# Scaling the gathered expert rows on ScalarE, and adding them on VectorE in two wide instructions

## The chip, the cores and the metric

The kernel runs on one core of a Trainium2 chip. A core has TensorE (matmuls; PE in the profile, PEld for its weight loads), VectorE (DVE), ScalarE (ACT), GpSimd (POOL) and SyncE (SP), which issues most DMAs. Each engine works through its own list of instructions in order; semaphores hold one engine until another has come far enough. The metric is the device time of one execution in microseconds (us), as the median of several runs.

## What is computed

Two batches of 2048 tokens with 128 features go through four residual blocks, all in 32-bit floats: a chunked linear attention with decay, a mixture of experts, a rotating cumulative sum ("rotor"), and the same mixture of experts again. The change touches the end of each mixture:

```python
x = x + _L0_attn_a_ref(_layernorm(x), W_write, W_read, W_beta, decay)
x = x + _L0_ffn_ref(_layernorm(x), gate_w, dense_1_w, dense_1_b, dense_2_w, dense_2_b)
x = x + _L0_attn_b_ref(_layernorm(x), Wk, Wv, Wo, freqs)
x = x + _L0_ffn_ref(_layernorm(x), gate_w, dense_1_w, dense_1_b, dense_2_w, dense_2_b)

# _L0_ffn_ref, 8 experts, TOP_K = 2
weights, sel = jax.lax.top_k(xf @ gate_w, k=2)
weights = softmax(weights)
h = swiglu(einsum('ecd,td->tec', dense_1_w, xf) + dense_1_b)
y = einsum('edf,tef->ted', dense_2_w, h) + dense_2_b
out = einsum('tkd,tk->td', take_along_axis(y, sel[:, :, None], axis=1), weights)
```

For each token the outputs of its two experts are taken, each is multiplied by its weight, and both are added to the residual stream.

## The kernel before

The tokens lie as 32 tiles of 128 rows. Four tiles are a group, so there are 8 groups a layer and 16 over the two mixtures; groups 0 to 7 belong to the first and 8 to 15 to the second. The residual stream `xres` stays in SBUF. After the attention's scan (up to about 385 us) everything else is one long schedule.

A mixture is worked off in stages of two or three groups: seven in all, of 12 to 16 pairs of blocks, 92 pairs together. A block is 128 rows that go to one expert. For each stage VectorE chooses the two experts of each token and computes where its row goes (`choose`, `place_rows`). GpSimd writes the normalized rows to their places in HBM with indirect DMAs (`scatter`, L843). SyncE loads pairs of blocks back (`xb`). TensorE and the others compute the experts. SyncE stores the results (`yd<-ysb`). GpSimd gathers, for each tile and each of the two experts, 128 result rows into `yg` with an indirect DMA (L913): eight DMAs a group, into one of two buffers. VectorE adds them to `xres`, multiplied by the weight in `wsel` (L1978): eight instructions of 128x128 a group. Behind a group's add come, in the first mixture, the rotor's parts (`rotor_stat`, `rotor_rows`, ..., `rotor_add`) and the routing of the second mixture (`route_...`); in the second, the store to `out_dram` (L710). The gather of a group waits until the add two groups earlier has freed its buffer.

One pair z takes these steps. TensorE turns its rows (L1472), ScalarE copies them as `hi` (L1204), and VectorE makes the remainder `lo` (L2023). TensorE multiplies by the first weights (`up`, L1488 to L1490). ScalarE applies the gelu (`gs`, L1211, two halves), VectorE clips the other half (`vact`, L2030) and multiplies (`hmid`, L2034). TensorE turns the product (L1499), ScalarE copies it (`hmt`, L1218), TensorE multiplies by the second weights (L1514, L1515), and ScalarE copies the result (`ysb`, L1224). The steps of neighbouring pairs interleave: at its place z TensorE does up(z), the turning of pair z-1 and the down product of z-2.
- up(z+1) waits for lo(z+1) and for the clip of pair z, which frees its PSUM bank.
- The turning of z waits for hmt(z-1), the down product for ysb of the pair before.

All other parts are put between these steps by the table `PLAN`, written out by hand: it gives for each half place ("slot") 2z or 2z+1 a list of parts, and each engine runs those that concern it at that place. In the pair's order of each engine slot 2z lies here:
- VectorE: lo(z+1), slot 2z, clip and hmid of z, slot 2z+1.
- ScalarE: hi(z+1), gs(z), slot 2z, hmt(z-1), ysb(z-2), slot 2z+1.

The adds of groups 0 to 15 stand in slots 44, 50, 72, 74, 96, 118, 133, 140, 176, 178, 200, 206, 214, 219, 240 and 249. Those of groups 6, 7, 13 and 15 are odd. Slots 96, 133 and 140 lie between stages, where there are no pairs, and 240 and 249 behind the last pair.

## Time and profile before

| | us |
|---|---|
| Median of three runs | 862.98 |
| Lowest and highest | 860.92, 865.35 |
| Profiled execution, device time | 864.8 |
| its span, first to last instruction | 863.1 |
| TensorE busy | 627.8 |
| VectorE busy | 568.1 |
| GpSimd busy | 462.7 |
| ScalarE busy | 406.5 |
| Mean granted TensorE clock | 0.782 of full |

The views are the page of one execution (busy times, the chain of work that ended last), lists of groups of instructions and of waits, and the timeline, which shows instructions in order of time. In the timeline a number in brackets is the idle time of that engine before the instruction, with what ended it.

### The profile page before, as it was taken

The page shows a single profiled execution, that of the slowest core. Times are in us where ns is not written, and L with a number is a line of the kernel's source. Part 1 is how long each engine was busy: PE and PEld are TensorE (multiplying, and loading weights), DVE is VectorE, ACT ScalarE, POOL GpSimd, SP SyncE. Part 2 cuts the span into 40 slices and gives each one's busy share as a digit, 9 for nine tenths or more (in the row PEclk, how much of TensorE's full clock was granted, in tenths as well). Part 3 has the DMA queues.
Part 4 walks back from the last instruction along what each step waited for, and adds up shares of the span by engine and source line. Part 5 has one row for each costly group of instructions (what it writes and reads, how often), then busy time and mean ns, then how long its engine had stood idle before and what let it go on. Part 6 is the DMA issues. An engine that isn't in the chain of part 4 may idle for free.

```text
span 863.1 us, 28058 instructions
## 1 busy us (share of the span) xinstructions
PE 627.8 (73%) x11001; PEld 535.7 (62%) x11001; DVE 568.1 (66%) x1592; ACT 406.5 (47%) x969; POOL 462.7 (54%) x475
## 2 busy tenths in 40 slices
PE   0764557767777878777999699966983697998940
PEld 0763446656666767656888578854772476877830
DVE  4899997353333565756676488875977595955722
ACT  3829446842323332534656355633551445554520
POOL 3499084127423266446757607667356576276624
PEclk9775756655676666757999799995995699998985
DMA  6244300000000000011334324322221232334512
GB/s 203 61 146 122 98 3 4 5 3 4 5 5 4 5 5 10 23 63 43 105 101 137 81 70 110 97 69 80 80 63 49 62 108 78 107 117 124 137 55 61
DMA packets 81809, 58.35 MB, mean 68 GB/s; under 512 B 9996, under 2 KB 76306, under 8 KB 81428
## 3 DMA queue, kind: packets, MB, share of 16 engines
q1 hardware_dynamic: 69652, 36.35, 14.8%
q0 software_dynamic: 8192, 16.79, 6.4%
q10 hardware_dynamic: 3840, 3.42, 1.3%
q8 instruction: 94, 1.54, 0.7%
q14 instruction: 31, 0.25, 0.1%
HBM read 28.22 MB, written 28.31 MB: 65 GB/s over the span
## 4 chain that ended last, share of the span: by engine, by line
PE 31%; POOL 25%; DVE 21%; issue 15%; DMA 5%; ACT 3%; POOLq 0%; SPq 0%; DVEq 0%; ACTq 0%
POOL xs L843 12%; PE quad L1245 11%; POOL yg L913 8%; PE bank L1245 4%; PE quad L1514 3%; DMA xc<-in_L_attn_a_out_dram 2%; DVE att L1668 2%; PE bank L1440 2%; PE quad L1488 2%; DVE xres L1978 2%; DVE sq L1667 2%; PE bank L1329 2%; POOL products L783 2%; PE quad L1490 2%; PE quad L1489 2%
## 5 line engine op out<-in xcount | busy, mean ns | idle before, releaser
L913 POOL DMA_INDIRECT yg<-yd,idx x128 | 128.1, 1001 | 91.9 <-DMA yd<-ysb 39.8
L843 POOL DMA_INDIRECT xs<-hrow,idx x128 | 131.4, 1027 | 39.1 <-issue 35.9
L1211 ACT ACTIVATE gs<-quad 128x256 f32<-128x256 f32 x184 | 70.2, 384 | 87.4 <-PE quad L1490 87.3
L1488 PE MATMUL quad<-w_hi,hi 128*128 x184 | 84.4, 459 | 36.6 <-DVE vact L2030 28.2
L1514 PE MATMUL quad<-w2t,hmt 128*128 x736 | 110.1, 286 | 0.6 <-ACT ysb L1224 0.6
L1514 PEld LDWEIGHTS quad<-w2t,hmt 128*128 128x128 f32 x736 | 99.3, 196 | 0.9 <-issue 0.8
L1900 DVE STREAM_TRANSPOSE state<-quad 128x64 f32<-128x64 f32 x128 | 31.9, 249 | 92.9 <-PE quad L1245 92.0
L2030 DVE TENSOR_SCALAR vact<-quad 128x256 f32<-128x256 f32 x184 | 72.7, 419 | 24.1 <-ACT gs L1211 23.1
L1245 PE MATMUL quad<-step,state 32*32 32x48 f32 x2048 | 66.8, 254 | 14.3 <-issue 9.5
L1490 PE MATMUL quad<-w_hi,lo 128*128 x184 | 75.7, 412 | 0.0
L1489 PE MATMUL quad<-w_lo,hi 128*128 x184 | 75.2, 408 | 0.0
L1245 PE MATMUL quad<-pkx,ex_u 32*32 32x48 f32 x2048 | 65.7, 251 | 8.5 <-issue 6.9
L1488 PEld LDWEIGHTS quad<-w_hi,hi 128*128 128x128 f32 x184 | 36.1, 196 | 53.1 <-issue 47.9
L2023 DVE TENSOR_TENSOR lo<-bank,hi 128x256 fp32r<-128x256 f32 x92 | 38.8, 421 | 44.5 <-ACT hi L1204 43.9
L2034 DVE SCALAR_TENSOR_TENSOR hmid<-gs,vact 128x512 f32<-128x512 f32 x92 | 63.9, 694 | 3.2
L1218 ACT ACTIVATE hmt<-bank 128x512 f32<-128x512 f32 x92 | 54.8, 596 | 21.6 <-PE bank L1499 18.6
L1978 DVE SCALAR_TENSOR_TENSOR xres<-yg,wsel,xres 128x128 f32<-128x128 f32 x128 | 36.5, 347 | 39.0 <-DMA yg<-yd,idx 38.3
L1245 PEld LDWEIGHTS quad<-step,state 32*32 32x32 f32 x2048 | 44.0, 135 | 25.9 <-issue 15.9
L1224 ACT ACTIVATE ysb<-quad 128x256 f32<-128x256 f32 x92 | 35.2, 383 | 49.9 <-PE quad L1515 49.8
L1499 PE MATMUL bank<-ident,hmid 128*128 128x128 f32 x368 | 57.2, 279 | 1.9 <-DVE hmid L2034 1.9
L1245 PEld LDWEIGHTS quad<-pkx,ex_u 32*32 32x32 f32 x2048 | 50.1, 143 | 12.2 <-issue 11.7
L1515 PE MATMUL quad<-b_split,ones_r 128*128 x184 | 57.0, 310 | 0.0
(273 smaller groups left out, 1535.0 us busy)
## 6 DMA issues: line engine op xcount, KB each, us to landing
xb<-xs SPq DMA_DIRECT2D x92, 128.0 KB
yd<-ysb SPq DMA_DIRECT2D x92, 128.0 KB, 1.9
xs<-zeros SPq DMA_DIRECT2D x11, 512.0 KB, 3.6
xc<-in_L_attn_a_out_dram SPq DMA_DIRECT2D x2, 1024.0 KB
w1n<-in_L_ffn_dense_w_dram ACTq DMA_DIRECT2D x1, 2048.0 KB, 13.5
xs<-hrow,idx POOLq DMA_INDIRECT x128
yg<-yd,idx POOLq DMA_INDIRECT x128
out_dram<-xres SPq DMA_DIRECT2D x8, 256.0 KB, 2.7
```

Source lines behind the costliest of these rows:

```text
L843: pool.indirect_dma_start(xs[ROWS_AT[s]], bass.IndirectOffsetOnAxis(idx[s][:, k, t:t + 1], 0), hrow[:, tile + t, :], None).then_inc(sem(f" ...
L913: pool.indirect_dma_start(yg[c % 2][:, k, q, :], None, yd[ROWS_AT[s]][0:2 * stage_pairs(s) * P, :], bass.IndirectOffsetOnAxis(idx[s][:, k, ...
L1211: act.activation(gs[n % 2][:, k, :], bank[2 + k][:, 0:F], ACT.Gelu_apprx_sigmoid).then_inc(sem("gelu"), 1)
L1245: mm = pe.matmul(dest[q, :], stationary[q, :, :].rearrange("p k d -> p (k d)"), moving[q, :], start=start, stop=stop)
L1488: pe.matmul(bank[2 + k][:, :], hi[n % 2][:, k, :], high, start=True, stop=False)
L1489: pe.matmul(bank[2 + k][:, :], hi[n % 2][:, k, :], low, start=False, stop=False)
L1490: pe.matmul(bank[2 + k][:, :], lo[n % 2][:, k, :], high, start=False, stop=True).then_inc(sem("up"), 1)
L1499: mm = pe.transpose(bank[1][:, at:at + P], hmid[n % 2][:, k, c * P:(c + 1) * P], ident[:, :])
L1514: pe.matmul(dest, hmt[n % 2][:, k, c, :], w2_of[:, expert, c, :].rearrange("p a d -> p (a d)"), start=(c == 0), stop=False)
L1515: mm = pe.matmul(dest, ones_r[:, :], b2_split[:, expert, :].rearrange("p a d -> p (a d)"), start=False, stop=True)
L2030: dve.tensor_scalar(vact[n % 2][:, k, :], bank[2 + k][:, F:2 * F], 1 + LIMIT, 1 - LIMIT, ALU.min, ALU.max).then_inc(sem("clip"), 1)
L2034: dve.scalar_tensor_tensor(out=hmid[n % 2][:, :, :].rearrange("p k f -> p (k f)"), in0=gs[n % 2][:, :, :].rearrange("p k f -> p (k f)"), s ...
```

## The change

The weighted sum is split in two. ScalarE gets a new part `scale` in the same slot as `add` and just ahead of it: for both experts and the four tiles of a group it multiplies the gathered 128x128 rows in place in `yg` by their column of weights, eight activations with the function Copy. It waits for the gather and for the weights, and raises the semaphore `scaled`. VectorE's `add` waits for `scaled` and then adds all four tiles of each expert in one instruction of 128x512, two a group, with a wait for the first between them. The last step of the weights' computation now raises `weights`, which ScalarE reads. All slots stay as they are, for all 16 groups; the diff shows the table's lines for one of them.

```diff
-            206: [("add", 11)],
+            206: [("scale", 11), ("add", 11)],
...
+                    if part == "scale":
+                        s = stage_of_group(i)
+                        act.wait_ge(sem("weights"), s + 1)
+                        act.wait_ge(sem(f"gathered{i % 2}"), 16 * TOPK * GT * (i // 2 + 1))
+                        for k in range(TOPK):
+                            for q in range(GT):
+                                at = group_place(i) + q - stage_tiles(s)[0]
+                                ins = act.activation(yg[i % 2][:, k, q, :], yg[i % 2][:, k, q, :], ACT.Copy, scale=wsel[s][:, k, at:at + 1])
+                        ins.then_inc(sem("scaled"), 1)
...
-                    link(dve.tensor_tensor(wsel[s][:, 1, :], wsel[s][:, 0, :], odds[:, 0:n], ALU.mult))
+                    dve.tensor_tensor(wsel[s][:, 1, :], wsel[s][:, 0, :], odds[:, 0:n], ALU.mult).then_inc(sem("weights"), 1)
+                    dve.wait_ge(sem("weights"), s + 1)
...
                     if part == "add":
-                        s = stage_of_group(i)
-                        dve.wait_ge(sem(f"gathered{i % 2}"), 16 * TOPK * GT * (i // 2 + 1))
+                        dve.wait_ge(sem("scaled"), i + 1)
                         for k in range(TOPK):
-                            for q in range(GT):
-                                at = group_place(i) + q - stage_tiles(s)[0]
-                                ins = dve.scalar_tensor_tensor(out=xres[:, tile + q, :], in0=yg[i % 2][:, k, q, :], scalar=wsel[s][:, k, at:at + 1],
-                                                               in1=xres[:, tile + q, :], op0=ALU.mult, op1=ALU.add)
+                            ins = dve.tensor_tensor(here, here, yg[i % 2][:, k, :, :].rearrange("p q d -> p (q d)"), ALU.add)
                             if k == 0:
                                 link(ins)
                         ins.then_inc(sem("added"), 1)
```

ScalarE around the add of group 11 (slot 206), before: the pair's two gelus, then the copies of the two pairs ahead of it.

```order
L1204 ACTIVATE hi_171<-bank 128x256
L1211 ACTIVATE gs_162<-quad 128x256 x2
L1218 ACTIVATE hmt_169<-bank 128x512
L1224 ACTIVATE ysb_177<-quad 128x256
L1204 ACTIVATE hi_170<-bank 128x256
```

ScalarE at the same place, now (the same instructions have line numbers nine higher):

```order
L1213 ACTIVATE hi_171<-bank 128x256
L1220 ACTIVATE gs_162<-quad 128x256 x2
L1199 ACTIVATE yg_176<-yg_176,wsel_203 128x128 x8
L1227 ACTIVATE hmt_169<-bank 128x512
L1233 ACTIVATE ysb_177<-quad 128x256
L1213 ACTIVATE hi_170<-bank 128x256
```

The eight scales stand between the gelus and `hmt`, with `ysb` and the next `hi` behind.

VectorE at the same place, before and then now: the add stands ahead of the clip `vact`.

```order
L2023 TENSOR_TENSOR lo_173<-bank,hi_171 128x256
L1978 SCALAR_TENSOR_TENSOR xres<-yg_176,wsel_203,xres 128x128 x8
L2030 TENSOR_SCALAR vact_164<-quad 128x256 x2
L2034 SCALAR_TENSOR_TENSOR hmid_166<-gs_162,vact_164 128x512
L2023 TENSOR_TENSOR lo_172<-bank,hi_170 128x256
```

```order
L2029 TENSOR_TENSOR lo_173<-bank,hi_171 128x256
L1985 TENSOR_TENSOR xres<-xres,yg_176 128x512 x2
L2036 TENSOR_SCALAR vact_164<-quad 128x256 x2
L2040 SCALAR_TENSOR_TENSOR hmid_166<-gs_162,vact_164 128x512
L2029 TENSOR_TENSOR lo_172<-bank,hi_170 128x256
```

Eight instructions have become two, and nothing else has moved on VectorE. ScalarE around groups 2 and 3 (slots 72 and 74), now:

```order
L1220 ACTIVATE gs_162<-quad 128x256 x2
L1183 ACTIVATE ht_182<-quad 128x512
L1122 ACTIVATE hrow<-xres,mean,rstd 128x128 x4
L1199 ACTIVATE yg_175<-yg_175,wsel_200 128x128 x8
L1227 ACTIVATE hmt_169<-bank 128x512
L1233 ACTIVATE ysb_179<-quad 128x256
L1213 ACTIVATE hi_170<-bank 128x256
L1220 ACTIVATE gs_163<-quad 128x256 x2
L1199 ACTIVATE yg_176<-yg_176,wsel_200 128x128 x8
```

At group 2 the scales stand behind two parts of the routing (`ht`, `hrow`) that share the slot; at group 3, one pair later, directly behind the gelus. The lists of TensorE, GpSimd and SyncE hold the same instructions as before.

## Rows read from the trace of the kernel before

**Rows 1.** The page: busy us of each engine, and the last chain by engine.
```profile
PE 627.8 (73%) x11001; PEld 535.7 (62%) x11001; DVE 568.1 (66%) x1592; ACT 406.5 (47%) x969; POOL 462.7 (54%) x475
...
PE 31%; POOL 25%; DVE 21%; issue 15%; DMA 5%; ACT 3%; POOLq 0%; SPq 0%; DVEq 0%; ACTq 0%
```

**Rows 2.** Waits from 470 us on: who for whom, us in total, times, longest.
```profile
ACT gs L1211 <- PE quad L1490: 72.6, 130, 9.5
...
DVE xres L1978 <- DMA yg<-yd,idx: 38.3, 5, 18.2
...
PE quad L1488 <- DVE vact L2030: 23.6, 20, 8.3
```

**Rows 3.** Timeline at groups 1 and 11: start, us, engine, instruction, [idle before it].
```profile
495.89 0.77 ACT L1211 ACTIVATE gs<-quad 128x256 f32<-128x256 f32 x2
...
498.60 0.75 DVE L2030 TENSOR_SCALAR vact<-quad 128x256 f32<-128x256 f32 x2
...
793.36 2.30 DVE L1978 SCALAR_TENSOR_TENSOR xres<-yg,wsel,xres 128x128 f32<-128x128 f32 x8
...
793.90 0.38 ACT L1211 ACTIVATE gs<-quad 128x256 f32<-128x256 f32 x1 [0.25 <-PE quad L1490]
...
795.58 0.75 DVE L2030 TENSOR_SCALAR vact<-quad 128x256 f32<-128x256 f32 x2
...
796.25 0.49 PE L1488 MATMUL quad<-w_hi,hi 128*128 x1 [0.64 <-DVE vact L2030]
```

**Rows 4.** Timeline at groups 0, 13 and 15, the last add.
```profile
483.03 2.36 DVE L1978 SCALAR_TENSOR_TENSOR xres<-yg,wsel,xres 128x128 f32<-128x128 f32 x8 [7.52 <-DMA yg<-yd,idx]
...
817.00 0.38 ACT L1224 ACTIVATE ysb<-quad 128x256 f32<-128x256 f32 x1 [0.53 <-PE quad L1515]
...
819.74 0.42 DVE L2023 TENSOR_TENSOR lo<-bank,hi 128x256 fp32r<-128x256 f32 x1
...
856.49 2.31 DVE L1978 SCALAR_TENSOR_TENSOR xres<-yg,wsel,xres 128x128 f32<-128x128 f32 x8 [7.65 <-DMA yg<-yd,idx]
```

**Rows 5.** Timeline of VectorE in a part of the rotor: three products of 128x512.
```profile
623.72 0.68 DVE L2009 TENSOR_TENSOR vc<-trace,cos_t 128x512 f32<-128x512 f32 x1
...
624.32 0.68 DVE L2009 TENSOR_TENSOR vc<-trace,sin_t 128x512 f32<-128x512 f32 x1
...
625.04 0.69 DVE L2013 TENSOR_TENSOR retr<-vc 128x512 f32<-128x512 f32 x1
```

**Rows 6.** ScalarE: two timeline rows, then two groups (count | busy us, mean ns).
```profile
190.77 0.41 ACT L1140 ACTIVATE pkx<-pk 128x256 f32<-128x256 f32 x1
191.07 0.89 ACT L1142 ACTIVATE pkx<-pk,pair_mask 128x256 f32<-128x256 f32 x2
...
L1190 ACT ACTIVATE hrow_r<-xres,soft_mean,sumsq 128x128 f32<-128x128 f32 x32 | 13.1, 482 | 3.8 <-DVE soft_mean L1991 3.8
...
L982 ACT ACTIVATE early_w<-bank,pair_mask 128x128 f32<-128x128 f32 x32 | 10.3, 392 | 0.0
```

**Rows 7.** Timeline at group 2, group 4, and behind group 7.
```profile
541.76 1.64 ACT L1122 ACTIVATE hrow<-xres,mean,rstd 128x128 f32<-128x128 f32 x4
...
542.73 0.75 DVE L2030 TENSOR_SCALAR vact<-quad 128x256 f32<-128x256 f32 x2
...
543.59 0.50 PE L1488 MATMUL quad<-w_hi,hi 128*128 x1
...
586.30 0.57 ACT L1183 ACTIVATE ht<-quad 128x512 f32<-128x512 f32 x1
...
592.10 0.42 DVE L2023 TENSOR_TENSOR lo<-bank,hi 128x256 fp32r<-128x256 f32 x1 [2.24 <-ACT hi L1204]
...
665.44 0.16 DVE L1791 TENSOR_SCALAR var<-moments 128x4 f32<-128x4 f32 x1
...
667.58 1.04 POOL L818 TENSOR_TENSOR rstd<-var,half 128x4 f32<-128x4 f32 x1
```

**Rows 8.** Stretches: length, busy (count) of PE, PEld, DVE, ACT, POOL, granted clock.
```profile
719.00:722.50 3.50, 0.00 (x0) 0.00 (x0) 1.37 (x4) 1.21 (x4) 3.00 (x3) 1.00 0.40 112
722.50:727.70 5.20, 5.13 (x25) 4.53 (x26) 4.18 (x17) 2.36 (x7) 4.33 (x5) 0.67 0.19 50
727.70:733.00 5.30, 5.30 (x37) 4.62 (x36) 2.98 (x10) 4.29 (x12) 1.53 (x2) 1.00 0.28 74
```

More of the change, by code:

```diff
@@ L446, in build @@
             43: [("gather", (1, 0))],
-            44: [("add", 0), ("gather", (1, 1))],
+            44: [("scale", 0), ("add", 0), ("gather", (1, 1))],
             46: [("gather", (1, 2)), ("rotor_stat", 0)],
@@ L450, in build @@
             48: [("rotor_rows", 0), ("gather", (1, 3))],
-            50: [("rotor_turn", 0), ("add", 1)],
+            50: [("rotor_turn", 0), ("scale", 1), ("add", 1)],
             51: [("rotor_ht", 0)],
@@ L470, in build @@
             71: [("route_power", 9), ("route_shift", 9), ("route_turn", 8)],
-            72: [("route_ht", 8), ("route_rows", 9), ("add", 2), ("gather", (3, 3))],
+            72: [("route_ht", 8), ("route_rows", 9), ("scale", 2), ("add", 2), ("gather", (3, 3))],
             73: [("route_gates", 8), ("gather", (4, 0))],
-            74: [("route_keep", 8), ("route_turn", 9), ("add", 3), ("gather", (4, 1))],
+            74: [("route_keep", 8), ("route_turn", 9), ("scale", 3), ("add", 3), ("gather", (4, 1))],
             75: [("route_ht", 9)],
@@ L493, in build @@
             95: [("rotor_power", 3), ("rotor_shift", 3)],
-            96: [("route_turn", 10), ("rotor_rows", 3), ("add", 4)],
+            96: [("route_turn", 10), ("rotor_rows", 3), ("scale", 4), ("add", 4)],
             97: [("scatter", (3, 7))],
@@ L514, in build @@
             117: [("route_gates", 11)],
-            118: [("route_keep", 11), ("add", 5)],
+            118: [("route_keep", 11), ("scale", 5), ("add", 5)],
             119: [("rotor_out", 4), ("gather", (7, 0))],
@@ L529, in build @@
             132: [("rotor_ht", 5), ("place_rest", 4)],
-            133: [("rotor_value", 5), ("scatter", (4, 1)), ("add", 6)],
+            133: [("rotor_value", 5), ("scatter", (4, 1)), ("scale", 6), ("add", 6)],
             135: [("rotor_mul", 5), ("scatter", (4, 2))],
@@ L534, in build @@
             139: [("rotor_back", 5), ("scatter", (4, 4))],
-            140: [("add", 7)],
+            140: [("scale", 7), ("add", 7)],
             141: [("rotor_out", 5)],
@@ L568, in build @@
             175: [("route_gates", 14)],
-            176: [("route_keep", 14), ("route_turn", 15), ("add", 8)],
+            176: [("route_keep", 14), ("route_turn", 15), ("scale", 8), ("add", 8)],
             177: [("route_ht", 15)],
-            178: [("route_gates", 15), ("add", 9)],
+            178: [("route_gates", 15), ("scale", 9), ("add", 9)],
             179: [("route_keep", 15)],
@@ L587, in build @@
             198: [("gather", (10, 3))],
-            200: [("add", 10), ("gather", (11, 0))],
+            200: [("scale", 10), ("add", 10), ("gather", (11, 0))],
             201: [("gather", (11, 1))],
@@ L597, in build @@
             213: [("gather", (13, 0))],
-            214: [("add", 12), ("gather", (13, 1))],
+            214: [("scale", 12), ("add", 12), ("gather", (13, 1))],
             216: [("gather", (13, 2))],
             217: [("gather", (13, 3))],
-            219: [("add", 13)],
+            219: [("scale", 13), ("add", 13)],
             232: [("gather", (14, 0))],
@@ L605, in build @@
             238: [("gather", (14, 3))],
-            240: [("add", 14), ("gather", (15, 0))],
+            240: [("scale", 14), ("add", 14), ("gather", (15, 0))],
             243: [("gather", (15, 1))],
@@ L609, in build @@
             247: [("gather", (15, 3))],
-            249: [("add", 15)],
+            249: [("scale", 15), ("add", 15)],
         }
```

## The prediction

> **What bounds the kernel now.** I read the page first: busy times and the chain that ended last [rows 1]. No engine is full. TensorE is busy 73% of the span, VectorE 66%, ScalarE 47%, GpSimd 54%, and the chain is shared by TensorE (31%), GpSimd (25%) and VectorE (21%), with ScalarE at 3%. So the free time on ScalarE says nothing yet: what counts is where in each engine's order the new work lands.
>
> Then the lists of waits and of groups [rows 2]. ScalarE's longest wait is for the up matmuls (72.6 us from 470 us on), TensorE's is for VectorE's clip (23.6 us), and VectorE's old add waits 38.3 us for gathers, but in five of the sixteen groups only. In the other eleven the gathered rows lie ready when VectorE comes.
>
> Last the timeline around one add. Group 11 is typical [rows 3]: VectorE starts its eight multiply-adds at 793.36, just as ScalarE starts the first of the pair's two gelus (the second runs 793.90 to 794.28). The clip stands behind the add and starts at 795.58; TensorE has run dry and waits 0.64 us for it, until 796.25. Every pair of the FFN is such a ring: matmul, gelu, clip, next matmul. In the stretches with pairs TensorE is otherwise full (5.30 of 5.30 us in one such stretch, [rows 8]), so what it loses in one pair it cannot win back.
>
> **The change part by part.**
>
> Taken away: eight multiply-adds of 128x128, 2.22 us from their start to that of the next VectorE instruction (793.36 to 795.58, [rows 3]). In their place stand two adds of 128x512. That form took 0.68 us at L2009 and 0.69 at L2013; a semaphore wait lies between the two new ones as between those, which start 0.72 us apart (624.32 to 625.04), and an instruction that follows without a wait starts 0.60 behind (623.72 to 624.32) [rows 5]. So 0.72 + 0.60 = 1.32 us, and VectorE saves 0.9 us a group, 14 us of its 568.
>
> Added on ScalarE: eight scaled copies of 128x128, SBUF to SBUF, with one column of scales. No row of before is just this. The nearest is L1142, the same operation on 256 columns: two of them end 0.89 us after the first starts and one takes 0.50, so they start 0.39 to 0.40 apart, and the unscaled L1140 is followed 0.30 us after its own start, 0.10 less for no column [rows 6]. From above it is bounded by the 128x128 with columns for both scale and bias (L1190: 13.1 us for eight runs of four is 1.64 a run, less 0.48 for the last: 0.387 apart), from below by the 128x128 scaled copy out of PSUM (L982: 10.3 us for sixteen runs of two is 0.64 a run, less 0.39: 0.25 apart). I take 0.30: L1190 less the 0.10 of its second column. The block is then 7 x 0.30 + 0.39 = 2.5 us; the ends are 2.1 and 3.2.
>
> The Trainium skill (ScalarE: Activation LUTs, What ACT_TABLE_LOAD costs) gives 186 ns + 0.833 ns a column + 93 ns for each pointer operand, less 93 ns of overlap: an estimate by that page is 0.29 us apart, 2.4 us a block, and the sum below would be 27 and not 28. The page also speaks against this edit, as does the section on the TRN2 errata in VectorE: DVE Perf Modes: the price is mostly per instruction, and ScalarE gets eight small ones. No row shows it for exactly this form.
>
> Moved: the wait for the gather goes from VectorE to ScalarE, and VectorE waits for the scales. Queued behind a scale on ScalarE are hmt of the pair before, ysb of the pair before that, and hi of the next pair; behind the add, as before, the clip, hmid and lo. TensorE waits for all of these.
>
> Now group by group. An even slot puts the scale behind both gelus of its pair.
> - Groups 1, 3, 5, 8, 9, 11, 12 find ScalarE at the gelus. The new clip starts at the gelus' end + 2.5 + 1.32. For 11 that is 794.28 + 3.82 = 798.1 and not 795.58: +2.5 us. For 1 the gelus end at 495.89 + 0.77 = 496.66 and the clip comes at 500.5 and not 498.60 [rows 3]: +1.9. Read in the same way the seven give 1.9, 2.2, 2.5, 2.2, 2.6, 2.5 and 2.4: 16.3.
> - Groups 0, 10 and 15 wait for their gather, so block and adds come in full: 2.5 + 1.32 - 2.22 = 1.6 each (0 and 15 in [rows 4]). Group 15 is the last work but for the store; 4.9 in all.
> - Group 2 stands behind ht and four route rows that end at 543.4. Block to 545.9, clip at 547.2 and not 542.73. TensorE starts 0.67 us behind a clip's start (795.58 to 796.25), so at 547.85; before it came at 543.59 because of its own queue, and loses 4.25 us [rows 7].
> - Group 13, an odd slot, starts the block behind ysb at 817.4 and holds back lo: 819.74 becomes 821.2, +1.45 [rows 4].
> - Group 4 falls where the scatters set the pace (the first blocks of the next stage land at 590.93). The block starts where ht does now (586.30) and ends at 588.8, the adds at 590.2, and VectorE's statistics, the root on GpSimd and the shift follow, which take 2.8 us; lo, at 592.10, comes at about 592.95: +0.9 [rows 7].
> - Groups 6, 7 and 14: nothing. 6 delays the products behind it by 1.6 us, 7 gives 0.9 of it back (its scales are long done), and the rest goes into slack: GpSimd takes var, ready at 665.60, only at 667.58, between its scatters. 14's work takes 3.8 us in place of 2.3, out of the 7.65 us in which VectorE then waits for the last gather [rows 4, 7]. Without that cover each would cost up to 1.6.
> Sum: 16.3 + 4.9 + 4.25 + 1.45 + 0.9 = 27.8 us.
>
> TensorE's clock: behind at least 3.5 us without a matmul it fell to its lower level, 1.2 GHz, for part of the next stretch (722.5 to 727.7 at 0.67 on average, [rows 8]); the 5.13 us of work there would be 3.4 at 2.4 GHz, so 1.7 us are lost. Behind the 0.64 us at 796.25 it stayed up. Group 2's stall, 4.3 us, is like the first; the others, 2.2 to 3.1 us, lie between. I charge one such episode, 1.7 us; none and eight are the bounds.
>
> Against the profiled execution (864.8 us, of it 863.1 span) that is 864.8 + 27.8 + 1.7 = 894.3; the median of the runs is 1.8 us lower, so **892 us**.
>
> **The rivals.**
> (a) The clock falls behind every long stall. Eight episodes in place of one add 7 x 1.7 = 12 us: 904. For it: the half clock at 722.5. Against: these stalls are shorter. The Trainium skill (TensorE: Matmul & The Clock Gate, HAM oscillation) holds that waits between bursts of matmuls throw the clock back each time; the stretch from 722.5 on agrees, the one behind 796.25 doesn't.
> (b) The stalls are caught up, because the engines behind ScalarE have spare time. Then only the tail (1.6) and the delays in front of the scatters (group 4, and say a quarter of the rest) remain: 864 to 878, about 870. For it: TensorE idles 27% of the span. Against: those idle times lie in front of scatters and gathers, that start only once the delayed route work is done.
> (c) Faster: ScalarE runs ahead of VectorE and has the rows scaled before VectorE comes. Then each of the twelve exposed adds is 0.9 us shorter, 11 us: about 852. It decides at 2.5 us: ScalarE must reach its place that much before VectorE. Only group 7 has that lead, with nothing on ScalarE between its scales and those of 6; at group 11 ScalarE comes 0.9 us after VectorE (794.28 against 793.36) and not 2.5 before.
> (d) Upper bound of the copy, 3.2 us a block: 12 x 0.7 = 8 us more, 900, and with (a) 912. The lower one gives 12 x 0.4 = 5 us less, 887.
>
> **How the numbers follow.** Forecast, 878 to 900: 0.62; its lower end is the cheapest copy without a clock episode (885) less 7 us, as if a quarter of the stalls were made good, its upper end (d). (a), 900 to 906: 0.18. (b), 864 to 878: 0.12. (c), about 852: 0.04. (d) with (a), over 906: 0.04. The range from 878 to 906 holds 0.80. About 0.5% is what a measurement of this kernel can tell from no change: faster 0.04, same 0.03 (the low end of (b)), slower 0.93.
>
> **What would show it.** The scaled copies should take 0.37 to 0.40 us each, eight in 2.3 to 2.6. Behind each even add TensorE's wait for the clip at L1488 should be 2 to 3 us where it was 0.6, and VectorE should wait for ScalarE in front of most adds, some 25 to 30 us in all. The last gather should land some 28 us later, and the end stand 1.6 us further behind it. I am wrong if TensorE's waits grow by less than a microsecond a group, if the copies take 0.48 us, or if the granted clock in the stages with pairs drops by several episodes.

## The result, and the profile after

| | before | changed |
|---|---|---|
| Median | 862.05 us | 902.05 us |
| Lowest and highest of four | 860.92, 865.35 | 901.05, 902.94 |
| Ratio, with its 95% interval | | 1.0432 (1.0402 to 1.0461) |
| Profiled execution, its span | 864.8, 863.1 | 902.15, 900.2 |

The change costs 40 us. The forecast was 892; the time is 10 us above it, inside the whole range (878 to 906), but in the part of it, 900 to 906, that rival (a) had. The profiled executions differ by 37.4 us. The quotient of the two medians is 1.0464 and the recorded ratio 1.0432, so a difference of two ratios below can be some us less than that of the medians.

The changed file is longer, so lines have moved: gs is L1220 (it was L1211), hi L1213, lo L2029, vact L2036, hmid L2040, the up matmuls L1497 to L1499, the add L1985. The scaling is L1199.

The page of the changed kernel, against [rows 1]: busy times and the last chain.

```profile
PE 642.1 (71%) x11001; PEld 547.7 (61%) x11001; DVE 553.8 (62%) x1496; ACT 442.1 (49%) x1097; POOL 464.1 (52%) x475
...
PE 35%; POOL 21%; DVE 20%; issue 14%; ACT 4%; DMA 4%; POOLq 0%; SPq 0%; ACTq 0%; DVEq 0%
```

VectorE has 14.3 us less to do, as worked out. TensorE has the same 11001 matmuls, and they take 14.3 us more; the mean granted clock fell from 0.782 to 0.774. These rows are the first sign of what the forecast had too low.

Waits from 470 us on, against [rows 2]: who for whom, us in total, times, longest.

```profile
DVE xres L1985 <- ACT yg L1199: 85.8, 15, 20.7
ACT gs L1220 <- PE quad L1499: 81.6, 127, 2.8
...
PE quad L1497 <- DVE vact L2036: 46.9, 20, 9.9
...
ACT yg L1199 <- DMA yg<-yd,idx: 30.4, 4, 14.0
```

TensorE's wait for the clip has doubled, from 23.6 to 46.9 us. VectorE's wait for the add is now one for ScalarE and holds the wait for the gathers too (38.3 us before), so 47.5 us of it are new, 15 times a block and some lateness more.

The lines of the new instructions: least, median and most ns of one.

```profile
L1199 ACT ACTIVATE yg<-yg,wsel x128: 384/389/403, 482.1 to 895.6; 128x128 f32<-128x128 f32 x128
...
L1985 DVE TENSOR_TENSOR xres<-xres,yg x32: 683/692/741, 484.6 to 896.8; 128x512 f32<-128x512 f32 x32
```

The timeline at groups 1, 2 and 11 (start, us, engine, instruction, idle before it), against [rows 3, 7].

```profile
501.01 0.79 PE L1497 MATMUL quad<-w_hi,hi 128*128 x1 [2.61 <-DVE vact L2036]
501.60 0.63 PE L1498 MATMUL quad<-w_lo,hi 128*128 x1
...
550.84 0.79 PE L1497 MATMUL quad<-w_hi,hi 128*128 x1 [4.19 <-DVE vact L2036]
551.43 0.63 PE L1498 MATMUL quad<-w_lo,hi 128*128 x1
...
819.75 2.44 ACT L1199 ACTIVATE yg<-yg,wsel 128x128 f32<-128x128 f32 x8
...
822.22 1.47 DVE L1985 TENSOR_TENSOR xres<-xres,yg 128x512 f32<-128x512 f32 x2 [3.21 <-ACT yg L1199]
...
823.60 0.75 DVE L2036 TENSOR_SCALAR vact<-quad 128x256 f32<-128x256 f32 x2
...
824.27 0.49 PE L1497 MATMUL quad<-w_hi,hi 128*128 x1 [3.09 <-DVE vact L2036]
```

At group 11 a reader can follow the forecast's working: the block starts 0.10 us before the second gelu's modelled end, takes 2.44, the add comes 2.47 behind the block's start, the clip 1.38 behind the add's, and TensorE has stood still for 3.09 us where it was 0.64. At groups 1 and 2 there is something more: the matmuls behind the stall take 0.63 us each, where the same matmul takes 0.39 elsewhere.

Stretches right behind the stalls of groups 1, 2, 10 and 12: length, busy (count) of PE, PEld, DVE, ACT, POOL, granted clock.

```profile
501.01:503.74 2.73, 2.73 (x7) 2.16 (x8) 2.63 (x14) 0.38 (x1) 0.03 (x1) 0.50 0.21 60
550.84:553.56 2.72, 2.72 (x6) 2.04 (x7) 1.23 (x4) 0.38 (x1) 2.23 (x2) 0.50 0.29 83
808.88:811.60 2.72, 2.72 (x6) 2.04 (x7) 1.53 (x4) 0.38 (x1) 2.11 (x3) 0.50 0.72 202
...
841.80:844.50 2.70, 2.70 (x7) 2.02 (x8) 1.50 (x4) 0.38 (x1) 0.00 (x0) 0.51 0.66 176
```

A granted clock of 0.50 is the lower of the two levels, 1.2 GHz. Six up matmuls then take 2.9 us instead of 1.6 (501.01 to 503.94, and 817.79 to 819.44 at full clock). I counted the 552 up matmuls of the 92 pairs by their duration: over 0.55 us took 39 before, 76 in the changed kernel. The 37 more are the pairs behind the adds of groups 1, 2, 10 and 12 (six each), four of the pair behind 11, the last pair but one (six), and some elsewhere.

To see where the 37 us arose I took the start of each pair's clip in both traces, counted from the first pair's, and looked at how the distance grows. From the first clip to the start of the last hmid the stretch is 432.6 us before (394.95 to 827.58) and 470.7 after (393.85 to 864.53): 38.1 us more.

### The profile page after: what moved, and what is told of

The parts are those of the page before. It is cut to its first block, busy times and chain, and to the rows that moved or that the text cites. A ratio compares the mean times of both kernels' runs of the same rounds, so it can differ in the third digit from the quotient of the medians.

```text
span 900.2 us, 28106 instructions
## 1 busy us (share of the span) xinstructions
PE 642.1 (71%) x11001; PEld 547.7 (61%) x11001; DVE 553.8 (62%) x1496; ACT 442.1 (49%) x1097; POOL 464.1 (52%) x475
## 4 chain that ended last, share of the span: by engine, by line
PE 35%; POOL 21%; DVE 20%; issue 14%; ACT 4%; DMA 4%; POOLq 0%; SPq 0%; ACTq 0%; DVEq 0%
POOL xs L843 11%; PE quad L1254 10%; POOL yg L913 5%; PE bank L1254 4%; PE quad L1523 3%; PE quad L1497 3%; ACT yg L1199 3%; PE quad L1499 2%; PE quad L1498 2%; DVE att L1677 2%; DMA xc<-in_L_attn_a_out_dram 2%; PE bank L1449 2%; PE bank L1338 2%; DVE sq L1676 2%; PE bank L1508 2%
## 5 line engine op out<-in xcount | busy, mean ns | idle before, releaser
L1497 PE MATMUL quad<-w_hi,hi 128*128 x184 | 87.5, 476 | 57.5 <-DVE vact L2036 51.5
L1220 ACT ACTIVATE gs<-quad 128x256 f32<-128x256 f32 x184 | 70.2, 385 | 96.3 <-PE quad L1499 95.8
L1523 PE MATMUL quad<-w2t,hmt 128*128 x736 | 113.8, 292 | 0.6 <-ACT ysb L1233 0.6
L1523 PEld LDWEIGHTS quad<-w2t,hmt 128*128 128x128 f32 x736 | 102.9, 202 | 0.9 <-issue 0.8
L2036 DVE TENSOR_SCALAR vact<-quad 128x256 f32<-128x256 f32 x184 | 72.7, 419 | 30.3 <-ACT gs L1220 29.4
L1497 PEld LDWEIGHTS quad<-w_hi,hi 128*128 128x128 f32 x184 | 37.6, 204 | 73.3 <-issue 67.6
L1499 PE MATMUL quad<-w_hi,lo 128*128 x184 | 78.6, 427 | 0.0
L1498 PE MATMUL quad<-w_lo,hi 128*128 x184 | 77.8, 423 | 0.0
L1254 PE MATMUL quad<-step,state 32*32 32x48 f32 x2048 | 67.4, 255 | 13.2 <-issue 8.1
L1985 DVE TENSOR_TENSOR xres<-xres,yg 128x512 f32<-128x512 f32 x32 | 22.2, 694 | 86.4 <-ACT yg L1199 85.8
L2029 DVE TENSOR_TENSOR lo<-bank,hi 128x256 fp32r<-128x256 f32 x92 | 38.7, 421 | 47.0 <-ACT hi L1213 45.8
L2040 DVE SCALAR_TENSOR_TENSOR hmid<-gs,vact 128x512 f32<-128x512 f32 x92 | 63.8, 693 | 3.2
L1508 PE MATMUL bank<-ident,hmid 128*128 128x128 f32 x368 | 60.1, 289 | 1.9 <-DVE hmid L2040 1.9
L1508 PEld LDWEIGHTS bank<-ident,hmid 128*128 128x128 f32 x368 | 49.5, 152 | 15.6 <-issue 4.5
L1233 ACT ACTIVATE ysb<-quad 128x256 f32<-128x256 f32 x92 | 35.1, 382 | 47.5 <-PE quad L1524 46.8
```

What stands on the lines that cost most here:

```text
L1220: act.activation(gs[n % 2][:, k, :], bank[2 + k][:, 0:F], ACT.Gelu_apprx_sigmoid).then_inc(sem("gelu"), 1)
L1254: mm = pe.matmul(dest[q, :], stationary[q, :, :].rearrange("p k d -> p (k d)"), moving[q, :], start=start, stop=stop)
L1497: pe.matmul(bank[2 + k][:, :], hi[n % 2][:, k, :], high, start=True, stop=False)
L1498: pe.matmul(bank[2 + k][:, :], hi[n % 2][:, k, :], low, start=False, stop=False)
L1499: pe.matmul(bank[2 + k][:, :], lo[n % 2][:, k, :], high, start=False, stop=True).then_inc(sem("up"), 1)
L1508: mm = pe.transpose(bank[1][:, at:at + P], hmid[n % 2][:, k, c * P:(c + 1) * P], ident[:, :])
```

## Experiments

Theory: the stalls at the adds cost what the forecast worked out, and what is above it is the pairs that TensorE runs at 1.2 GHz behind them. Rival: the stalls themselves cost more than worked out, through queues on ScalarE or VectorE that run late. "Before" was run beside each; its median differed by up to 6 us between chips, so I compare ratios.

### TensorE kept at work in the stalls

```diff
             def up(n):
...
+                slot = 2 * (PLACE_OF[n] - 1)
+                if any(item[0] == "add" for item in PLAN.get(slot, ())):
...
+                    for _ in range(12):
+                        pe.transpose(bank[7][:, 0:P], ident[:, :], ident[:, :])
```

> The changed kernel with 12 transposes of the identity matrix put into TensorE's queue in the pair behind each even add slot, where TensorE otherwise stands still until the clip, their result used by nobody (at full clock 12 x 0.205 = 2.5 us, about the length of the stall). Nothing else is changed, and the stalls of VectorE stay. Theory (the 10 us by which the change costs more than the sum of the stalls are pairs that TensorE runs at half clock behind a stall): about 8 to 10 us back, 892 to 894 us, and no matmul of 0.63 us behind the adds; the waits of VectorE for ScalarE stay at 85 us. Rival (the excess is something else, such as VectorE's or ScalarE's queue running late behind a stall): 902 us or, since 12 transposes can end up to 0.5 us behind the clip, up to 906.

Measured: 889.28 us, ratio 1.0321 (1.0269 to 1.0373), where the changed kernel has 1.0432: about 1.1%, or some 10 us by the ratios (13 by the medians), is back, with nothing of the change's own work altered. The timeline at the pair behind group 1:

```profile
496.79 0.71 PE L1497 MATMUL bank<-ident 128*128 128x128 f32 x5
496.79 1.42 DVE L1992 TENSOR_TENSOR xres<-xres,yg 128x512 f32<-128x512 f32 x2 [2.50 <-ACT yg L1199]
...
498.80 0.49 PE L1504 MATMUL quad<-w_hi,hi 128*128 x1 [1.30 <-DVE vact L2043]
...
499.12 0.39 PE L1505 MATMUL quad<-w_lo,hi 128*128 x1
```

VectorE still waits for ScalarE (82.8 us in all), the clip comes no earlier by the plan, but the matmuls behind take 0.39 us. The transposes filled half of the stall only: one takes 0.11 and not 0.205 us, so 1.30 us of standing still were left at group 1 and 2.88 at group 2, and the clock stayed up behind both. Slow up matmuls: 44 of 552, close to the 39 of before. The page gives TensorE 638.6 us with the 120 transposes in it (14.7 us by their group), so 624 for the 11001 of the kernel.

This run also shows the stalls by themselves. The growth of the distance at each group, in us:

```
group                 0     1     2     3     4    5     8     9     10    11    12    13
forecast              1.6   1.9   4.25  2.2   0.9  2.5   2.2   2.6   1.6   2.5   2.4   1.45
changed kernel        1.62  1.69  4.37  3.24  0.90 2.63  2.13  2.48  3.37  2.46  2.23  1.92
with transposes       1.61  1.69  4.37  1.98  0.90 2.62  2.26  2.49  2.14  2.46  2.25  1.17
```

The forecast's twelve terms add up to 26.1 us; with the clock held up they measure 25.9. In the changed kernel the extra 1.3 us at group 3 is the slow pair right before, 0.7 of group 13's term is the slow pair behind group 12, and 1.3, 2.1, 1.2, 0.6 and 2.9 us stand behind groups 1, 10, 11, 12 and at the last pairs, where the filled kernel has none. From the first clip to the start of the last hmid it is 25.9 us longer than before (391.59 to 850.07), the changed kernel 38.1. Of these 12.2 us some 11 go with the clock. The other 1.2 are group 10's: the pair there is at half clock in all three traces, and the add starts later because the gather came later. From the issue of its last DMA to the first instruction that reads it the gather took 3.69 us in the changed kernel (800.71 to 804.40), 2.58 with transposes and 2.61 before.

That the whole stretch with transposes is longer by just the sum of the terms is chance in part. It holds another 2.1 us at the pairs 80 and 87, and some 2 us are regained elsewhere. Both of these losses go with the clock as well. Stretches from the first up matmul of the pairs 79 and 86, in the kernel before and in the changed one (columns as above):

```profile
690.57:694.57 4.00, 4.00 (x24) 3.21 (x24) 3.93 (x7) 1.37 (x3) 3.15 (x3) 1.00 0.08 33
722.57:728.57 6.00, 6.00 (x30) 5.25 (x31) 4.18 (x18) 2.77 (x7) 4.90 (x5) 0.72 0.17 44
```

```profile
704.47:708.47 4.00, 4.00 (x10) 2.45 (x11) 3.93 (x7) 0.77 (x2) 3.15 (x3) 0.61 0.08 33
737.15:743.15 6.00, 6.00 (x24) 5.32 (x25) 4.11 (x17) 2.11 (x6) 4.90 (x5) 0.52 0.15 44
```

The stalls ahead of them are the same (1.06 and 1.07 us, 4.44 and 4.39 us), the granted clock is not. In the half dose further down the same two stretches have 1.00 and 0.72, and both pairs behind them come without a loss. So the clock can also fall longer at a place whose stall the change left alone; what decided it there is open.

### VectorE's half alone

This kernel leaves the multiplication by the weights out.

```diff
-                        for k in range(TOPK):
-                            for q in range(GT):
-                                at = group_place(i) + q - stage_tiles(s)[0]
-                                ins = act.activation(yg[i % 2][:, k, q, :], yg[i % 2][:, k, q, :], ACT.Copy, scale=wsel[s][:, k, at:at + 1])
-                        ins.then_inc(sem("scaled"), 1)
...
-                        dve.wait_ge(sem("scaled"), i + 1)
+                        dve.wait_ge(sem(f"gathered{i % 2}"), 16 * TOPK * GT * (i // 2 + 1))
```

> The changed kernel without the 128 scalings on ScalarE: the experts' rows are added unweighted, in two wide instructions a group, and VectorE waits for the gathers itself as in the kernel before. This is the VectorE half of the change alone. Theory (the whole loss is ScalarE's block of 2.4 us ahead of the adds): the time falls below the kernel before by the saving of a wide pair of adds, 2.2 - 1.4 = 0.8 to 0.9 us in the 12 or 13 groups where VectorE is on the path, so about 852 us (849 to 856). Rival (the wide adds themselves, or their claim on the SBUF, cost something too): 860 or above.

Measured: 859.81 us, ratio 0.9966 (0.9935 to 0.9997). Both expectations missed: there is a gain, of about 3 us, but not 11. The distance shrinks by 0.9 to 1.0 us at each of the groups 0, 1, 2, 5, 8, 11 and 12, as expected, so the wide adds work as costed; at group 9 it shrinks by 0.2 only. It grows again elsewhere, most of all at group 10:

```profile
774.37 0.94 POOL L913 DMA_INDIRECT yg<-yd,idx  x1 [0.30 <-issue]
...
778.21 1.42 DVE L1979 TENSOR_TENSOR xres<-xres,yg 128x512 f32<-128x512 f32 x2 [5.69 <-DMA yg<-yd,idx]
...
780.22 0.79 PE L1491 MATMUL quad<-w_hi,hi 128*128 x1 [2.49 <-DVE vact L2030]
```

VectorE waits 5.69 us there for the gather, whose last DMA is issued at 774.37. The same place in the kernel before:

```profile
779.87 0.94 POOL L913 DMA_INDIRECT yg<-yd,idx  x1 [0.30 <-issue]
...
782.48 2.32 DVE L1978 SCALAR_TENSOR_TENSOR xres<-yg,wsel,xres 128x128 f32<-128x128 f32 x8 [4.33 <-DMA yg<-yd,idx]
```

The wait was 4.33 us there, so 1.4 us of what was saved is waited away. It isn't that the gather was issued late: from the last issue to the add it took 3.84 us in place of 2.61. The pair behind is at half clock, which it wasn't before (0.7 us). Pair 79 fell as well (1.0 us). So with the scaling for nothing, in this order of parts, the change had some 3 us to win.

### The hand-over without the work

```diff
-                                ins = act.activation(yg[i % 2][:, k, q, :], yg[i % 2][:, k, q, :], ACT.Copy, scale=wsel[s][:, k, at:at + 1])
...
+                        act.activation(yg[i % 2][:, 0, 0, 0:1], yg[i % 2][:, 0, 0, 0:1], ACT.Copy).then_inc(sem("scaled"), 1)
...
-                            ins = dve.tensor_tensor(here, here, yg[i % 2][:, k, :, :].rearrange("p q d -> p (q d)"), ALU.add)
+                            for q in range(GT):
+                                at = group_place(i) + q - stage_tiles(s)[0]
+                                ins = dve.scalar_tensor_tensor(out=xres[:, tile + q, :], in0=yg[i % 2][:, k, q, :], scalar=wsel[s][:, k, at:at + 1],
+                                                               in1=xres[:, tile + q, :], op0=ALU.mult, op1=ALU.add)
```

> The kernel before with its eight multiply-adds on VectorE, but behind a hand-over through ScalarE: at the place of the scaling ScalarE waits for the gathers, runs one in-place copy of a 128x1 column (about 0.2 us) and lets VectorE go. So the new dependence is there, and neither the 2.4 us block nor the wide adds. Theory (the block of 2.4 us is what costs, its place in ScalarE's queue costs the rest): VectorE would wait 0.3 to 1.0 us a group for ScalarE to come to its place, 5 to 12 us in all, 866 to 873 us. Rival (the place in the queue is free, as ScalarE is ahead of VectorE there): within 2 us of the kernel before.

Measured: 873.38 us, ratio 1.0111 (1.0055 to 1.0168), so the theory. The place in ScalarE's queue alone costs about 10 us, most of it at the groups 2 (3.0), 3 (2.0) and 10 (2.2). At group 2:

```profile
540.48 1.64 ACT L1122 ACTIVATE hrow<-xres,mean,rstd 128x128 f32<-128x128 f32 x4
...
542.02 0.19 ACT L1196 ACTIVATE yg<-yg 128x1 f32<-128x1 f32 x1
...
542.25 2.31 DVE L1984 SCALAR_TENSOR_TENSOR xres<-yg,wsel,xres 128x128 f32<-128x128 f32 x8 [2.95 <-ACT yg L1196]
...
545.15 0.79 PE L1493 MATMUL quad<-w_hi,hi 128*128 x1 [2.84 <-DVE vact L2036]
```

ScalarE is at its route rows until 542.0, and VectorE stands for 2.95 us for an activation of 0.19. The stall of 2.84 us behind it put this pair at half clock too. Not all of the 10 us is the queue, then: the slow pairs behind groups 2 and 10 cost 1.3 and 2.1 us in the changed kernel, and 1.2 of the 2.2 at group 10 is again a gather that took 3.83 us and not 2.61. (This profiled execution is the slowest of the four, 877.7 us.)

### Longer adds, and half a dose

```diff
-                            ins = dve.tensor_tensor(here, here, yg[i % 2][:, k, :, :].rearrange("p q d -> p (q d)"), ALU.add)
+                            for q in range(GT):
+                                ins = dve.tensor_tensor(xres[:, tile + q, :], xres[:, tile + q, :], yg[i % 2][:, k, q, :], ALU.add)
```

> The changed kernel with each group's two adds of 128x512 written as eight adds of 128x128, behind the same wait for ScalarE. Theory (each us that VectorE stays longer in the add is a us of the path): an add of 128x128 should stand near the old multiply-add, some 0.22 to 0.28 us, so the block is 1.9 to 2.2 us where it was 1.42, 0.5 to 0.8 us more in some 13 groups, 7 to 11 us in all, so 909 to 913 us. Rival (VectorE's part is hidden once it waits for ScalarE, since TensorE and ScalarE are late too): within 2 us of the changed kernel, 900 to 904.

Measured: 909.06 us, ratio 1.0541 (1.0490 to 1.0593), in the theory's range, 7 us over the changed kernel by the medians and 1% by the ratios. The small adds have this group (busy us, mean ns, idle before):

```profile
L1986 DVE TENSOR_TENSOR xres<-xres,yg 128x128 f32<-128x128 f32 x128 | 29.0, 286 | 87.8 <-ACT yg L1199 87.2
```

Eight of them span 1.83 us in place of 1.42; by the traces the twelve groups' terms are 4.9 us larger, 0.4 to 0.5 at most of them. The slow up matmuls are 82, on balance one more pair at half clock. So VectorE's own time is on the path behind the wait for ScalarE: the stall is block plus adds, as the forecast had it.

```diff
-                        for k in range(TOPK):
+                        for k in range(1):
...
+                        link(dve.tensor_tensor(here, here, yg[i % 2][:, 0, :, :].rearrange("p q d -> p (q d)"), ALU.add))
+                        for q in range(GT):
+                            at = group_place(i) + q - stage_tiles(s)[0]
+                            ins = dve.scalar_tensor_tensor(out=xres[:, tile + q, :], in0=yg[i % 2][:, 1, q, :], scalar=wsel[s][:, 1, at:at + 1],
+                                                           in1=xres[:, tile + q, :], op0=ALU.mult, op1=ALU.add)
```

> Half a dose: ScalarE scales only the first expert's four rows (block of 1.2 us), VectorE adds them in one wide instruction and takes the second expert's rows with the four multiply-adds of the kernel before. A stall is then 1.2 us shorter than in the changed kernel and VectorE's own work 0.4 us longer, so by the stalls alone 0.8 us less in some 13 groups, about 10 us less than 902: 891 to 893 us. Theory (the stalls make TensorE lose its clock besides, and with some 1.8 us of standing still instead of 2.6 to 4 it mostly keeps it): a further 6 to 9 us, 883 to 886 us, and of the pairs that the changed kernel runs at half clock behind groups 1, 2, 10, 11, 12 and 14 at most two are left. Rival (half clock is the same after a stall of either length): 891 to 893 us.

Measured: 893.44 us, ratio 1.0297 (1.0261 to 1.0333), which is 888 us on the scale of 862.7, between the two expectations. The slow up matmuls are 62, between 39 and 76. The pair behind group 1 kept its clock after a stall of 1.88 us, the one behind group 2 lost it after 3.47, and those behind 10, 11 and 12, after 2.3 to 2.4 us, began at full clock and fell in their course, three or four of their six up matmuls slow. So neither of the two plain expectations held: a shorter stall spares some of the clock, not all of it. The stalls by themselves follow the dose as worked out. Against the run with transposes, the terms of the groups 0, 1, 5, 8, 9, 11 and 12 are 0.6 to 0.85 us smaller, where 0.8 was expected.

### The add one pair later, and the scaling in pieces

```diff
-            200: [("scale", 10), ("add", 10), ("gather", (11, 0))],
+            200: [("scale", 10), ("gather", (11, 0))],
...
-            202: [("gather", (11, 2))],
+            202: [("add", 10), ("gather", (11, 2))],
```

> The changed kernel with the adds of the groups 0 to 5 and 8 to 14 moved one pair later than their scaling (in the plan two slots later, first in their slot), so that VectorE no longer waits for ScalarE's block of eight. Theory A (what costs is only that VectorE stands still; ScalarE has air, 49% busy): VectorE's waits for ScalarE fall from 85.8 to below 50 us, nearly all of the loss goes, and the shorter adds gain up to 0.8 us a group: 855 to 865 us. Rival B (ScalarE's own queue is as tight around the pairs: its copies hi, hmt and ysb now come 2.4 us late and TensorE waits for them): the stall comes back one step later at 1 to 2 us a group, 875 to 890 us.

Measured: 887.23 us, ratio 1.0219 (1.0183 to 1.0256): rival B. VectorE's two longest waits:

```profile
DVE lo L2031 <- ACT hi L1215: 63.0, 38, 9.1
DVE xres L1987 <- ACT yg L1201: 38.7, 4, 20.8
```

The wait for the scaled rows falls from 85.8 to the 38.7 us of the gathers, and the one for hi doubles, from 32.6 to 63.0. ScalarE is 49% busy, but in a pair it is a station of the ring like the others, and a block of 2.44 us in its queue is late for the next pair whoever reads the scaled rows.

```diff
+        SPREAD = (8, 9, 10, 11, 12, 13)
+        for group, first in zip(SPREAD, (176, 178, 200, 206, 214, 219)):
+            for piece in range(4):
+                PLAN[first + piece] = [("scale", (group, piece))] + PLAN.get(first + piece, [])
+            PLAN[first + 4] = [("add", group)] + PLAN.get(first + 4, [])
```

> The kernel before with the new form in the six groups of the second layer that no statistics wait for (8 to 13), but spread: ScalarE scales two rows in each of four half-slots (0.6 us a piece), and VectorE's two wide adds come in the half-slot behind them. Groups 0 to 7, 14 and 15 have the old eight multiply-adds. Theory (ScalarE's pauses take up pieces of 0.6 us): each of the six groups gives the 0.8 us of the shorter add back, some 4 to 5 us less than before, a ratio of 0.994 to 0.996. Rival (the kernel with the add one pair later showed that ScalarE's work is on the path at about 1.7 us a group even where VectorE doesn't wait): 2.4 us of scaling with most of it exposed, less 0.8, is 1 us a group, 4 to 9 us more, a ratio of 1.005 to 1.010.

Measured: 867.22 us against 865.8, ratio 1.0005 (0.9981 to 1.0029), between the two. In pieces of two rows the scaling costs about what the wide adds give back. VectorE's wait for hi, from 700 us on, is 26.7 us in 21 waits, where the kernel before has 13.2 in 15.

### The kernel before with its own stalls filled

If standing still costs the clock, the kernel before can gain too. It has 39 slow up matmuls, among them the pairs 23, 86 and 100 of the plan. Three runs put unused transposes into its stalls. The first:

```diff
             def up(n):
...
+                fill = {23: 38, 86: 20, 100: 6}.get(PLACE_OF[n], 0)
+                if fill:
...
+                    for _ in range(fill):
+                        pe.transpose(bank[7][:, 0:P], ident[:, :], ident[:, :])
```

> The kernel before, with nothing of the change, and unused transposes of the identity matrix in TensorE's queue at three of its own long stalls: 38 of them in pair 23 of the plan (stall of 8.3 us), 20 in pair 86 (4.4 us), 6 in pair 100 (1.6 us). Theory (the clock falls there because TensorE stands still): the pairs 23, 86 and 100, six matmuls of 0.63 us each in their first half, run at full clock, 1.0 to 1.5 us less each, 3 to 4.5 us in all: 858 to 860 us. Rival (half clock at these places has another cause): within 0.5 us of the kernel before.

Measured: 867.11 against 867.96 us, ratio 0.9995 (0.9976 to 1.0014). The fillings were too short by half, 4.2 and 2.5 us of standing still stayed in the pairs 23 and 86, and all three pairs were still at half clock. The run doesn't test the theory. The second, with 22 more ahead of the turning of pair 101's rows (not shown), against the first:

```diff
-                fill = {23: 38, 86: 20, 100: 6}.get(PLACE_OF[n], 0)
+                fill = {23: 74, 86: 40, 100: 8}.get(PLACE_OF[n], 0)
```

> The kernel before with longer fillings of its own stalls, since the 38 and 20 transposes of the run before filled only half of the stalls of 8.3 and 4.4 us (one takes 0.107 us, not 0.205), and the three pairs stayed at half clock: now 74 in pair 23, 40 in pair 86, and in pair 100 22 ahead of the turning of the rows for pair 101 and 8 ahead of its first product. Theory (standing still costs the clock): pairs 23, 86 and 100 run at full clock and each gives 1.0 to 1.5 us back, 3 to 4.5 us in all, less some tenths where a filling ends late: a ratio of 0.995 to 0.998 to the kernel before. Rival: the pairs stay at half clock, or the fillings take what they give: 1.000 or above.

Measured: 865.57 against 865.8 us, ratio 0.9995 (0.9969 to 1.0021). The three pairs ran at full clock (28 slow up matmuls), and up to group 9 the pairs were 3.3 us earlier than before. But no time was gained: 2.4 us of it were lost again at group 10 and in the pair behind.

```profile
780.70 2.32 DVE L1994 SCALAR_TENSOR_TENSOR xres<-yg,wsel,xres 128x128 f32<-128x128 f32 x8 [4.49 <-DMA yg<-yd,idx]
...
783.60 0.79 PE L1504 MATMUL quad<-w_hi,hi 128*128 x1 [3.44 <-DVE vact L2046]
```

The third, against the second:

```diff
-                fill = {23: 74, 86: 40, 100: 8}.get(PLACE_OF[n], 0)
+                fill = {23: 74, 86: 40, 100: 8, 101: 30}.get(PLACE_OF[n], 0)
```

> The kernel before with the fillings of the run before and 30 transposes more (3.2 us) in pair 101, where TensorE then stood still for 3.4 us behind VectorE's wait for the gathers of group 10, and the pair fell to half clock. Theory (what the three pairs 23, 86 and 100 had given back, some 3 us by that run's shift, was lost again at half clock in pair 101 and in a longer wait for the gathers): pair 101 at full clock, 1.2 us less than the run before, a ratio of 0.996 to 0.999 to the kernel before. Rival (the pause for the gathers takes whatever the pairs ahead of it give): a ratio within 0.001 of that of the run before, 0.9995.

Measured: 863.11 against 866.97 us, ratio 0.9953 (0.9934 to 0.9973), the theory, and the only version of this study that computes the weighted sum and beats both kernels by more than its interval. In pair 101:

```profile
779.02 3.44 PE L1497 MATMUL bank<-ident 128*128 128x128 f32 x30
782.72 0.49 PE L1504 MATMUL quad<-w_hi,hi 128*128 x1 [0.26 <-DVE vact L2046]
783.05 0.39 PE L1505 MATMUL quad<-w_lo,hi 128*128 x1
```

The profiled execution (span 863.6 us) doesn't show the gain of the medians. It is 3.0 us ahead up to group 11, and then this stands at group 12:

```profile
807.41 2.32 DVE L1994 SCALAR_TENSOR_TENSOR xres<-yg,wsel,xres 128x128 f32<-128x128 f32 x8 [3.00 <-DMA yg<-yd,idx]
...
810.32 0.79 PE L1504 MATMUL quad<-w_hi,hi 128*128 x1 [3.73 <-DVE vact L2046]
```

Before, this add began at 807.33 and waited for nothing. So the lead is waited away again, at the next gather, and the pair falls to half clock on top. This gather, too, was slow to land: 4.17 us from its last issue (803.24) to the add, where the add before came 2.89 us behind the issue and found the rows there. How often that happens among the other executions is open.

## Why the forecast came out 10 us low

- **ScalarE's block**, taken as 2.5 us from L1190 less a column [rows 6]: 2.44 us. **Two wide adds**, 1.32 us [rows 5]: 1.34 to 1.38. Both held. The rivals with the dearer or cheaper copy (d) are out.
- **The terms group by group** [rows 3, 4, 7] held, and are shown by the run with transposes: 26.1 us forecast, 25.9 measured, none of the twelve off by more than 0.6, and most by 0.2 at most. The largest misses are group 10 (1.6, measured 2.1), group 13 (1.45, measured 1.2) and group 3 (2.2, measured 2.0).
- **The step that failed is TensorE's clock.** The forecast charged one episode, 1.7 us, with none and eight as the bounds. Measured are six to seven: 37 more slow up matmuls, which cost some 11 us by the difference of the two pair stretches, and 2 us more at the pairs 79 and 86. Rival (a), 904 us with a chance of 0.18, is in substance what happened, and so is the forecast's own sign of being wrong, a clock that drops by several episodes. The argument against it was that these stalls, 2.2 to 3.1 us, are shorter than the 3.5 us behind which the clock had fallen; [rows 8] showed nothing between that and 0.64. But the trace of the kernel before had two such falls, which the forecast didn't read:

```profile
404.78 0.49 PE L1488 MATMUL quad<-w_hi,hi 128*128 x1 [2.69 <-DVE vact L2030]
...
405.63 0.63 PE L1488 MATMUL quad<-w_hi,hi 128*128 x1
...
776.81 0.41 PE L1472 MATMUL bank<-ident,xb 128*128 128x128 f32 x2 [1.95 <-DMA xb<-xs]
778.76 0.79 PE L1488 MATMUL quad<-w_hi,hi 128*128 x1 [1.55 <-DVE lo L2023]
```

Behind a wait of 2.69 us the fourth up matmul took 0.63 us, and behind two waits of 1.95 and 1.55 us the first took 0.79. With these rows more than one episode had to be charged for stalls of 2.2 to 3.1 us. The Trainium skill (TensorE: Matmul & The Clock Gate, HAM oscillation) holds that waits for data between bursts of matmuls throw the clock back each time; the changed kernel agrees behind groups 1, 2, 10 and 12, with 0.50 to 0.51 granted, and not behind groups 3 and 8, where the up matmuls took 0.39 us.
- **The last group** was to stand 1.6 us further behind the last gather. It does: 893.55 to 897.44 is 3.89 us where the eight multiply-adds took 2.31. The store behind it took 1.5 us less than before, so in the profiled span this doesn't show; in which executions it does is open.
- **No cost at groups 6, 7 and 14**: no longer stall was found there. The pairs 80 and 87 came 1.0 and 1.1 us later, behind a lower granted clock in the pairs 79 and 86 (0.61 for 1.00, 0.52 for 0.72), so this is the clock's term too.
- **VectorE's wait for ScalarE** was to be 25 to 30 us. It is 85.8, of which 38.3 had been the gathers'; 47.5 are new. That sign was sized too low: it counted a block in front of most adds, but not the block behind the gathers' landing and ScalarE's lateness at groups 2 and 3. The time doesn't hang on it.
- **Rival (b)**, that the stalls are caught up, is out: hardly any microsecond was. **Rival (c)**, 852, is out too, and more than the forecast knew: even with the scaling for nothing the time is 860, since group 10's gather, 1.2 us slower to land, and two more pairs at half clock take a large part of the 0.9 us a group.
- In parts, by the ratios: the wide adds alone give 3 us, the hand-over through a busy queue costs 10, and the transposes show 10 to 13 us of clock. The hand-over has some clock in it too, so these parts overlap. The rest of the 40, about 20 us, is left for the block of 2.44 us in front of the clip; no run has this part alone, and the run with half a block stands 12 us below the changed kernel by the ratios, clock included.

## What to carry to other kernels

An engine that is half idle on average can be full where the work lands: look at what stands in its queue at that place, and count the block as exposed if any engine of the ring is behind it, even when the reader of its result comes a pair later. Where a change lengthens TensorE's stalls to 2.3 us or more, expect half clock behind most of them (here 1.2 to 2 us a pair; the pair behind 2.68 us at group 8 was spared), look in the trace of before for stalls of that length and the matmuls behind them, or fill the stall with unused matmuls sized from a row of just that form. A gain of a few us ahead of a wait for a gather may be waited away there.

## What the runs showed of the hardware that was not expected

- Stalls of nearly the same length ended differently: behind 2.61 us at group 1 the up matmuls took 0.63 us each, behind 2.68 us at group 8 they took 0.39. The timeline of the changed kernel at group 8:

```profile
752.14 1.42 DVE L1985 TENSOR_TENSOR xres<-xres,yg 128x512 f32<-128x512 f32 x2 [3.06 <-ACT yg L1199]
...
754.15 0.49 PE L1497 MATMUL quad<-w_hi,hi 128*128 x1 [2.68 <-DVE vact L2036]
...
754.48 0.39 PE L1498 MATMUL quad<-w_lo,hi 128*128 x1
```

- The clock can fall in the middle of a pair: behind group 11 the first up matmul took 0.49 us, the second 0.46 and the third 0.63, in a stream without a pause.
- Twelve transposes of one tile, 1.3 us of work, in a stall of 2.6 us were enough to keep the clock, and at group 2 they left 2.88 us of standing still behind which it stayed up; 20 in a stall of 4.4 us left 2.48 us, and the pair behind was at half clock. Transposes of the same tile follow each other every 0.11 us, though one by itself is listed with 0.27 us.
- The same gather landed up to 1.3 us later in some traces than in others. From the issue of group 10's last DMA to its first reader three traces have 2.5 to 2.6 us (before, with transposes, the first filling of the kernel before), and seven have 3.1 to 3.9. In each of the seven, and in none of the three but for one that starts 0.03 us ahead of the reader, a packet of the queue that the profile calls "instruction" (16 KB, 0.92 to 0.99 us) starts in between. The 4.17 us at group 12 above has such a packet too, of 1.30 us. That it holds the gather back is likely and not tested.
